# Twelve filler products of TensorE added in two places of a state-space scan on eight cores

**Trace summary.** One profiled execution on the slowest core, in us unless ns is written; L12 is line 12 of the kernel. 1 busy time (PEld: TensorE's weight loads), 2 busy tenths in 40 slices (PEclk: granted clock), 3 DMA queues, 4 the chain that ended last, 5 costly groups with the idle time before them and its releaser, 6 DMA issues. The chain is left out here.

```text
span 435.3 us, 10538 instructions; the slowest of 8 cores (426.2 to 435.3 us)
## 1 busy us (share of the span) xinstructions
PE 355.8 (82%) x4047; PEld 256.8 (59%) x4047; DVE 325.0 (75%) x757; ACT 225.5 (52%) x485; POOL 177.7 (41%) x198
## 2 busy tenths in 40 slices
PE   0077968988888989889989885998989976969896
PEld 0064746976667977678867674464655543545353
DVE  2584777788788987888858788888999887793222
ACT  1322895676776958877568653266633313230230
POOL 5115352215561233632154521653778754561100
PEclk9997995899998999999989999898999996898976
DMA  6779905434357096350710210000000000000001
GB/s 146 200 199 248 217 4 147 116 98 108 145 148 201 8 137 211 94 146 2 139 15 2 64 33 10 2 1 0 2 0 3 2 0 0 2 0 2 0 0 46
DMA packets 18707, 31.53 MB, mean 72 GB/s; under 512 B 3274, under 2 KB 12209, under 8 KB 18402
## 3 DMA queue, kind: packets, MB, share of 16 engines
q1 hardware_dynamic: 18078, 29.24, 27.2%
q10 hardware_dynamic: 388, 1.24, 1.2%
q0 software_dynamic: 192, 0.39, 0.3%
HBM read 30.25 MB, written 0.50 MB: 71 GB/s over the span
## 5 line engine op out<-in xcount | busy, mean ns | idle before, releaser
L1256 POOL TENSOR_TENSOR shift<-key_bias,neg_max 128x384 bf16<-128x384 bf16 x64 | 53.0, 858 | 66.2 <-DVE neg_max L1056 66.2
L2078 POOL TENSOR_TENSOR y<-y,products 128x328 f32<-128x328 f32 x48 | 60.3, 1257 | 45.4 <-DVE products L1999 41.4
L1798 ACT ACTIVATE decay<-dt,a_neg 128x326 f32<-128x326 f32 x48 | 27.0, 565 | 48.5 <-DVE factors L2016 47.9
L1550 PE MATMUL quad<-u,wC 128*128 128x328 f16 (+1 forms) x240 | 45.2, 323 | 8.2 <-DVE products L1999 8.2
L1550 PE MATMUL quad<-u,wB 128*128 128x328 f16 (+1 forms) x240 | 43.7, 315 | 2.1 <-DVE products L1982 2.1
L1999 DVE TENSOR_TENSOR products<-quad,factors 128x656 f32<-128x656 f32 x45 | 36.8, 817 | 8.6 <-PE quad L1550 8.5
L2016 DVE TENSOR_TENSOR_SCAN factors<-decay,products 128x328 f32<-128x328 f32 x48 | 39.9, 831 | 0.1
L1550 PEld LDWEIGHTS quad<-u,wC 128*128 128x128 f16 (+1 forms) x240 | 22.3, 102 | 25.0 <-DVE products L1999 13.9
L1056 DVE TENSOR_REDUCE neg_max<-txt_scores 128x6 f32<-128x768 f32 x32 | 29.1, 950 | 9.0 <-PE txt_scores L651 9.0
L881 ACT ACTIVATE probsT<-txt_scores 128x768 f32<-128x768 f32 x32 | 25.9, 809 | 17.7 <-PE txt_scores L668 16.8
L1550 PEld LDWEIGHTS quad<-u,wB 128*128 128x128 f16 (+1 forms) x240 | 24.3, 101 | 14.5 <-DVE products L1982 2.4
(11 more groups left out here) (317 smaller groups left out, 890.7 us busy)
## 6 DMA issues: line engine op xcount, KB each, us to landing
w_raw<-in_w SPq DMA_DIRECT2D x12, 192.0 KB
w_raw<-in_w SPq DMA_DIRECT2D x4, 576.0 KB
stage<-in_wB SPq DMA_DIRECT2D x12, 192.0 KB
tok_w<-in_tok_w SPq DMA_DIRECT2D x2, 1152.0 KB, 11.9
stage<-in_wC SPq DMA_DIRECT2D x12, 192.0 KB
w_qkv_raw<-in_wqkv SPq DMA_DIRECT2D x9, 240.0 KB
tok_xT<-in_tok_xT SPq DMA_DIRECT2D x2, 912.0 KB, 15.0
w_raw<-in_w SPq DMA_DIRECT2D x4, 384.0 KB
```

The costliest lines, as they stand in the source:

```text
L1256: nc.gpsimd.tensor_tensor(shift[:, r], key_bias[:, g % B:g % B + 1, :].to_broadcast([P, 3, S]), neg_max[:, r].unsqueeze(2).to_broadcast([P ...
L1550: last = nc.tensor.matmul(bank[:, 0:W2T], w[0:r, piece, a, at], u16[0:r, j, b, :], start=(k == 0), stop=(k == len(PASSES) - 1))
L1798: nc.scalar.activation(decay[:, n % 2, :, 1:], dt[:, j, segment(n)].rearrange("p (s t) -> p s t", s=2)[:, :, 1:], ACT.Exp, scale=a_neg[:, ...
L2078: nc.gpsimd.tensor_tensor(total, total, cstate_of(m), ALU.add).then_inc(s_acc, 1)
```

**Timings so far.**

| what | value |
|---|---|
| time, median of 3 runs | 436.5 us (436.14 to 438.46) |
| the profiled execution | 437.07 us, span of its slowest core (core 4) 435.3 us |
| spans of the eight cores | 431.2, 435.0, 426.2, 434.4, 435.3, 429.4, 433.8, 430.8 us |
| busy on core 4: PE, DVE, ACT, POOL | 355.8, 325.0, 225.5, 177.7 us |
| granted TensorE clock, core 4: 288-296, 298-300, 302-360 us | 1.00, 0.50, 1.00 |
| granted clock, core 4: 360-364, 364-372, 372-376 us | 0.75, 0.50, 0.97 |
| granted clock, core 0: 290-302, 346-360, 360-364, 364-368, 368-376 us | 1.00, 1.00, 0.79, 0.78, 1.00 |
| waits of L1999 for PE at the start of the first scan | none on core 0, 1.54 to 1.55 us on the other seven |
| waits of L1999 for PE in 355-378 us | 2.2 us on core 0, 1.4 on core 2, 4.7 to 4.9 on the other six |
| three products of `keep_busy` in a row (L1566, 278.22 us) | 0.81 us |
| second scan, core 4: the products of units 7, 8, 9 start | 349.47, 350.87, 353.17 us |
| second scan, core 4: residual adds (L1911); L1999 of unit 8 | 350.50 to 351.63; starts at 355.57 us |

**Computes.**

```python
def step(s, inputs):
    dt_t, u_t, B_tt, C_tt = inputs
    dt_e = dt_t[..., None]
    s = s * jnp.exp(dt_e * A) + dt_e * B_tt * u_t[..., None]
    y = jnp.sum(C_tt * s, axis=-1) + D * u_t
    return (s, y)
# Bt = (u_conv @ WB + bB).reshape(B, L, dm, 16); Ct = (u_conv @ WC + bC).reshape(B, L, dm, 16)
# h = h + scan(layernorm(h)) @ Wo + bo, and then h = h + slot_experts(layernorm(h))
```

**Change tried.** Five filler products into bank 1 are issued behind the first two units' B products, and seven into bank 7 ahead of the products of unit 8 of the second scan, once the residual adds of the first pair are done.

```diff
@@ -1658,6 +1658,9 @@
                             if n in front and not last_pair:
                                 front[n][0](j + 1, *front[n][1:])
+                            if n == 8 and not first:
+                                pe.wait_ge(K["h2"], j)
+                                keep_busy(pb[7], 7)
                             if m == UNITS // 2:
 
                                 pe.wait_ge(ssm_weights.low_done, ssm_weights.N_PIECES)
@@ -1665,6 +1668,7 @@
                                 input_products(0)
                                 pe.wait_ge(F["up"], NPAIR)
                                 input_products(1)
+                                keep_busy(pb[1], 5)
                             if n == UNITS - 2 and not last_pair:
                                 pe.wait_ge(F["lo"], j + 2)
                             unit_products(m)
```

**Forecast.** The prediction took VectorE to set the pace at TensorE's full clock and to wait for products at half clock. Its sum was 436.5 - 1.55 = 434.95 us, predicted as 434.9 us, range 431.8 to 437.0 us.

**Outcome.** The edit saved 0.61% of the run time.

Twenty runs of each kernel, taken together, gave a median of 435.78 us after (433.19 to 451.85) and 438.08 us before (435.89 to 440.43). The ratio is 0.9939, with a 95% interval of 0.992 to 0.9958: 0.6% faster, about 2.7 us. The two medians lie only 2.3 us apart, because three of the twenty executions after (440.84, 441.12 and 451.85 us) fell in a slower state, in which some cores show a lower clock, and the ratio leaves these out. The profiled execution after took 436.37 us; its cores took 427.7 to 434.6 us.

A forecast was written before the change was run, and what follows sets the result against it.

The forecast's parts named there:

- The first fall of the clock: Start of the first scan: five fillers in TensorE's 2.08 us rest prevent the fall, saving VectorE's waits, 1.55 us.
- Nothing behind it gives it back: Start of the first scan: the 1.55 us lie on the chain handing banks back and forth, so all stay saved.
- The seven fillers: Unit 8, second scan: they end by 353.5, cost nothing, and fill rests at units 9 and 10 that lowered no clock.
- The waits at unit 12 should stay: Second scan, behind the 3.49 us rest: VectorE's waits, 2.64 us the longest, stay on most cores, including the slowest.
- the case that busier work before the rest holds the clock: Second scan, ahead of unit 12: the busier stretch holds the clock through the 3.49 us rest, some 3 us more: 432 us.
- the likeliest case of a change within 0.5%: Whole kernel's time: within 0.5% had chance 0.58, against 0.35 for faster by over 0.5% and 0.07 for slower.

**Why the prediction was partly right.**

**What decided the outcome.** The kernel became 0.6% faster, and the main cause is the five fillers at the start of the first scan: they save 0.87 us in that scan, and because the second scan then comes earlier against the changes of TensorE's clock, the low clock behind the rest of 3.49 us that TensorE takes ahead of unit 12 (of the 24 steps of a scan) lasts 3.4 us instead of 10.2 on most cores, 2.73 us less. With the five fillers alone the ratio was 0.9913 (0.9881 to 0.9944) and the stages were those of the full change; with the seven alone it was 1.0005. With both groups and a delay of 0.96 us put in late in the first scan (seven more filler products there), the 10.2 us came back on six of eight cores and the ratio was 1.0009.

**The first fall of the clock: right.** The prediction said that five fillers in the rest of 2.08 us would leave about 1 us and keep the clock, and save 1.55 us of VectorE's waits. The rest left is 0.99 us, no core of the 32 in the four kernels profiled with these fillers shows a fall there (7 of 8 did before), and VectorE reaches unit 5 in 8.81 us instead of 10.39, which is 1.58 us less.

**"Nothing behind it gives it back": wrong.** By the end of the first scan 0.70 of the 1.58 us is gone again, so the term was worth 0.87. The timeline shows where: core 4 before, and then core 3 after, VectorE's instructions and GpSimd's (POOL), which adds up y.

```profile
312.26 0.81 DVE L1999 TENSOR_TENSOR products<-quad,factors 128x656 f32<-128x656 f32 x1
...
313.16 0.84 DVE L2016 TENSOR_TENSOR_SCAN factors<-decay,products 128x328 f32<-128x328 f32 x1
313.20 1.49 POOL L2078 TENSOR_TENSOR y<-y,products 128x328 f32<-128x328 f32 x1 [0.17 <-DVE products L1999]
```

```profile
309.65 0.82 DVE L2003 TENSOR_TENSOR products<-quad,factors 128x656 f32<-128x656 f32 x1
...
310.58 0.88 POOL L2082 TENSOR_TENSOR y<-y,products 128x328 f32<-128x328 f32 x1 [0.17 <-DVE products L2003]
310.62 1.54 DVE L2020 TENSOR_TENSOR_SCAN factors<-decay,products 128x328 f32<-128x328 f32 x1 [0.15 <-ACT decay L1802]
...
312.09 0.81 DVE L2003 TENSOR_TENSOR products<-quad,factors 128x656 f32<-128x656 f32 x1
```

One scan instruction takes 1.54 us instead of 0.84, and these 0.70 us are the ones given back. It takes 1.53 to 1.55 us on all 34 cores that kept their clock at the start, out of 48 in six kernels (before, after, each group of fillers alone, and both with seven or ten more late in the first scan), and 0.84 us on the 14 that lost it. What differs is which of the two engines starts first. On all 48 cores GpSimd's add starts 0.93 or 0.94 us behind VectorE's products. The scan starts 0.89 or 0.90 us behind them on the 14 cores, so ahead of the add, which then takes 1.48 to 1.50 us. On the 34 the scan waits for ScalarE's decays and starts 0.96 to 0.99 us behind the products, so behind the add, which then takes 0.88 or 0.89 us while the scan takes the 1.54. Another instruction shows the same: in the second scan a VectorE operation on 4 columns that starts 0.06 to 0.08 us behind such an add takes 0.83 us on all 48 cores, and one of the same form with no add beside it takes 0.16. So the loss goes with a start a few hundredths of a microsecond behind GpSimd's add; no run moved the add or the decays, so it is read from the order of the starts and was not tested. The core that kept its clock stood in the profile before, with 31.03 us for this stage where the others had 30.33, and would have told the net gain.

**The seven fillers: right.** The prediction said that they cost nothing and bring nothing, since they fill rests that did not lower the clock. That holds: unit 8's products start 1.52 us behind the fillers' start and VectorE loses nothing, and alone they change no stage by more than 0.3 us. The section Wait — 56ns, not 53.3ns? of TensorE: Matmul & The Clock Gate in the Trainium skill gives 215.7 ns from start to start of products of 512 columns at full clock; the trace agrees with 1.52 / 7 = 217 ns.

**"The waits at unit 12 should stay": wrong, and the largest miss.** The prediction left the rest of 3.49 us, the fall behind it and VectorE's waits there as they were. The rest stayed, and so did the fall on seven cores, but the waits of 4.7 to 4.9 us on six cores became 2.1 to 2.3 us on seven. The prediction took the length of the low clock as fixed by the rest. It named a gain of some 3 us there only for the case that busier work before the rest holds the clock; such a gain came, but with the seven fillers taken out it came just the same. What the runs show instead is that the length goes with where the fall lies against the work: over the 48 cores of the six profiled kernels, 10.2 us if it comes 1.29 to 0.70 us ahead of unit 12's products, 3.4 us from there to 0.42 us behind them, 6.8 us from 0.71 to 1.28 us behind, and none on six cores. From before to after the fall stayed where it was, 88.75 us behind an earlier fall ahead of the scans, while unit 12's products came about 0.9 us earlier. The section What's actually happening of the same page of the Trainium skill says that the activity monitor runs freely and isn't reset when a kernel starts, so that the point of change varies with where the work lands. By that, one rest may be met at any place; the trace agrees, with the same rest of 3.49 us followed by 0, 3.4, 6.8 or 10.2 us at half clock.

**The tail: not foreseen.** Before, seven cores had a low clock of 6.8 us between 413 and 427 us of the span; on five cores of the kernel after it comes between 402 and 416 us. These five take 41.20 to 41.32 us from unit 21 of the second scan to the expert outputs, the other three 39.84 to 40.04. In the medians that is 1.36 us more up to the expert outputs and 0.76 us less behind them, 0.6 us given back. No run took the tail's part by itself.

**The sum.** The forecast was 1.55 us less. The stages give 0.87 + 2.73 (1.78 and 0.95 at and behind unit 12) - 0.60 = 3.0 us less, and the time 2.7 us less. So the forecast had one term too large (1.55 for 0.87), put the largest, 2.73 us, at nothing, and lacked the 0.60 us given back in the tail. The measured 435.78 us is near the predicted 434.9, and part of that is luck: these misses partly cancel, and the kernel before also ran longer in the comparison, 438.08 us against the 436.5 us of its three first runs, and the ratio is what counts: 0.9939, just beyond the likeliest case of a change within 0.5%.

**What to carry to other kernels.**

In this kernel the fillers in a rest of TensorE were worth what VectorE had waited for at half clock, less what the next stage took back; a core of the same execution that kept its clock showed that net figure before anything was built. A change of a microsecond also moves all later work against the falls of the clock, and here that was worth more than its own gain (2.73 against 0.87 us). So a filler should be timed alone, and beside a plain delay, before a gain is put down to its place. Here fillers ahead of a rest of 3.49 us, behind which the clock fell on 42 of 48 cores, did nothing; the time came from the moment at which the rest was met. And a median over the cores of one profile is not the time, which the slowest core sets: with ten more fillers late in the first scan the medians of the stages came to 3.35 us less than before, and the time was the same.

**What the runs showed of the hardware.**

- A low clock of TensorE came in lengths of 3.4, 6.8 or 10.2 us. The same rest of 3.49 us was followed by each of them, and by no fall on 6 of 48 cores, while a rest of 2.08 us brought a fall on 7 of 8 cores in each of the two kernels without the five fillers.
- With both groups of fillers in place, a delay of 1.62 us on VectorE's path in the first scan took the low clock behind that rest away on five of eight cores; a delay of 0.96 us brought its 10.2 us back on six.
- Seven and ten fillers late in the first scan, in a stretch where TensorE had no rests, held VectorE up by 0.96 and 1.62 us, 0.22 us for each of the three more.
- One scan instruction of VectorE took 1.53 to 1.55 us on the 34 cores on which it started 0.03 to 0.05 us behind an add of GpSimd, and 0.84 us on the 14 on which it started 0.03 to 0.05 us ahead of it. The add took 0.88 or 0.89 us in the first case and 1.48 to 1.50 in the second. This was read from the traces; no run moved either engine.
